# Softmax attention on one Trainium2 core: product in halves, scores three items ahead, and a value projection moved

### What does this kernel compute?

```python
# second block: 8 heads of 64, weights chosen by a router
q, k, v = x @ wq, x @ wk, x @ wv                 # (625, 512), by head
scores = einsum('bhqd,bhkd->bhqk', q, k) / sqrt(d_k)
out = einsum('bhqk,bhkd->bhqd', softmax(scores), v) ; x = x + out @ wo
# third block: linear attention beside the message passing of the edges
q = softmax(x @ Wq.T + bq); k = softmax(x @ Wk.T + bk); v = x @ Wv.T + bv   # over the features of a head
context = einsum('bhtd,bhte->bhde', k, v)
out = einsum('bhtd,bhde->bhte', q, context) * D_inv + q
x = x + gnn(x, src, dst, ...) + out @ Wp.T + bp
```

### Which lines change?

The list of attention becomes one step an item. A step computes the score of item i, transposes item i-3, and has half of a product where its tiles are there: the first half of the query columns in the step that transposes the head's fourth tile, the second half in the step that transposes the next head's first tile. Scores use two pairs of PSUM banks in turn, transposes and half products the other two in turn. The three units of `v1` go into the first three steps. GpSimd and ScalarE split L1_q behind the attention items and no longer ahead of them. In the third block `v2` comes ahead of `qT2` on all engines, and VectorE's split of its weights one turn of its loop earlier.

```diff
-LAG = 2
+LAG = 3
+def attention_step(i):
+    turned = i - LAG
+    parts = []
+    if i < len(TILES):
+        parts.append(("v1", i))
+    if i < ITEMS:
+        parts.append(("score", i))
+    if 0 <= turned < ITEMS:
+        parts.append(("probT", turned))
+    if turned > 0 and turned % T == T - 2:
+        parts.append(("attn", turned // T * 2))
+    if turned > 0 and turned % T == 0:
+        parts.append(("attn", turned // T * 2 - 1))
+    return parts
+ATTENTION = [part for i in range(ATTENTION_STEPS) for part in attention_step(i)]
-... ("k2", 3), ("qT2", T), ("v2", 3), ("kv2", 1) ...
+... ("k2", 3), ("v2", 3), ("qT2", T), ("kv2", 1) ...
+TURNED_OR_ATTN = [u for u in ATTENTION if u[0] in ("probT", "attn")]
+for n in range(ITEMS):
+    SLOT[("score", n)] = SLOT[("score", 0)] ^ (n % 2 * 2)
+for n, u in enumerate(TURNED_OR_ATTN):
+    SLOT[u] = SLOT[("score", 0)] ^ (1 + n % 2 * 2)
...
# GpSimd (and ScalarE's weight_upper likewise)
             split_weight(WEIGHT["F_o"])
-            split_weight(WEIGHT["L1_q"])
             for i in range(ITEMS):
                 pool.wait_ge(rinv_ready, i + 1)
...
+            split_weight(WEIGHT["L1_q"])
...
# VectorE: negmax(i), rinv(i - 1), then the parts of step i - 1
-                _, head, turned = attention_steps(i - 1)
-                if head is not None: ...
-                if turned is not None: ...
+                for part, n in attention_step(i - 1) if i else ():
+                    if part == "v1": ...
+                    if part == "attn": ...
+                    if part == "probT": ...
...
-                if n == 5:
+                if n == 4:
                     split_weight(WEIGHT["L1_v"])
...
# TensorE
-            node_rows("v1", WEIGHT["F_v"])
-            pe.wait_ge(pt_padded, 1)
...
-                    if item == 0:
-                        wait_drained(pe, ("k1", K - 1))
+                    if item % (2 * T) == 0:
+                        wait_drained(pe, ("k1", head // 2))
...
+                if part == "v1":
+                    row_unit("v1", WEIGHT["F_v"], n, (XTh, XTl), None, None)
                 if part == "attn":
-                    wait_drained(pe, ("probT", T * head + T - 1))
-                    for h in range(2):
-                        queries = slice(h * HN, (h + 1) * HN)
-                        for t in range(T):
-                            ins = product(slot(u)[:, h, 0:HN], ...)
+                    wait_drained(pe, ("probT", T * head + (T - 1 if h else 2)))
+                    for t in range(T):
+                        ins = product(slot(u)[:, 0, 0:HN], ...)
...
             node_rows("k2", WEIGHT["L1_k"])
+            node_rows("v2", WEIGHT["L1_v"])
             wait_drained(pe, ("q2", 2))
             transposes("qT2", None, QS)
-            node_rows("v2", WEIGHT["L1_v"])
```

More of the change, by code:

```diff
@@ L75 @@
 UNITS += [(s + "0", i) for s, i in CONTEXT_AND_ROWS]
-LAG = 2
-UNITS += [("mean", 0), ("hidden", 0), ("logits", 0)] + [(s, i) for s, n in (("xt1", T), ("q1", K), ("k1", K), ("v1", 3)) for i in range(n)]
+LAG = 3
+UNITS += [("mean", 0), ("hidden", 0), ("logits", 0)] + [(s, i) for s, n in (("xt1", T), ("q1", K), ("k1", K)) for i in range(n)]
 ITEMS = HEADS * T
[L82 to L97, removed]
+ATTENTION_STEPS = ITEMS + LAG + 1
+def attention_step(i):
[13 more added lines that the diff above has]
+ATTENTION = [part for i in range(ATTENTION_STEPS) for part in attention_step(i)]
 UNITS += ATTENTION
 UNITS += [("proj1", i) for i in range(3)]
-UNITS += [(s, i) for s, n in (("xt2", T), ("hn", 2), ("q2", 3), ("k2", 3), ("qT2", T), ("v2", 3), ("kv2", 1)) for i in range(n)]
+UNITS += [(s, i) for s, n in (("xt2", T), ("hn", 2), ("q2", 3), ("k2", 3), ("v2", 3), ("qT2", T), ("kv2", 1)) for i in range(n)]
 UNITS += [(s + "2", i) for s, i in CONTEXT] + [("proj2", i) for i in range(3)]
@@ L960, in _ @@
             weight_upper(WEIGHT["F_o"])
[L961 to L965, removed]
             for part, n in ATTENTION:
@@ L974, in _ @@
                                  accum_out=rowsum[:, item:item + 1]).then_inc(drained_s, 1)
+                if part == "v1":
+                    u, tiles = ("v1", n), TILES[n]
+                    wait_filled(u)
+                    upper(u, VFh[:, tiles[0]:tiles[-1] + 1], slot(u)[0:P, 0:len(tiles), :])
                 if part == "attn":
-                    head = n
-                    u, o = ("attn", head), 64 * (head % 2)
+                    head, h = n // 2, n % 2
+                    u, o = ("attn", n), 64 * (head % 2)
                     wait_filled(u)
-                    upper(u, halves(XTh[o:o + 64, head // 2]), slot(u)[o:o + 64, :, 0:HN])
+                    upper(u, halves(XTh[o:o + 64, head // 2])[:, h], slot(u)[o:o + 64, 0, 0:HN])
                 if part == "probT":
@@ L985, in _ @@
                     upper(u, PTh[:, 4, c], slot(u)[0:P, 1, 0:P])
+            weight_upper(WEIGHT["L1_q"])
             layer_std(2)
@@ L1009, in _ @@
             weight_upper(WEIGHT["L1_p"])
[L1010 to L1013, removed]
             n_full[0] += 3
@@ L1022, in _ @@
                       by_pair(full2[0:P, i, 0:len(tiles) * D].rearrange("p (t d) -> p t d", d=D)))
+            for j in range(T):
+                u = ("qT2", j)
+                wait_filled(u)
+                upper(u, Q2h[:, :, tile_columns(j)], slot(u)[:, 0, 0:K * P].rearrange("p (k n) -> p k n", k=K))
             blocks_upper("2", KV2h, bd2_zeroed)
@@ L1394, in _ @@
                 ins.then_inc(drained_v, 1)
-            for m, tiles in enumerate(TILES):
-                u, j = ("v1", m), slice(tiles[0], tiles[-1] + 1)
-                rest(u, VFl[:, j], slot(u)[0:P, 0:len(tiles), :], VFh[:, j])
             v.memset(PTh[:, :, N:NT].bitcast(F32), 0.0)
             v.memset(PTl[:, :, N:NT].bitcast(F32), 0.0).then_inc(pt_padded, 1)
-            for i in range(ITEMS + LAG + 2):
+            for i in range(ATTENTION_STEPS + 1):
                 if i < ITEMS:
@@ L1409, in _ @@
                     v.reciprocal(rinv[:, n:n + 1], rowsum[:, n:n + 1]).then_inc(rinv_ready, 1)
-                _, head, turned = attention_steps(i - 1)
[L1412 to L1420, removed]
+                for part, n in attention_step(i - 1) if i else ():
+                    u = (part, n)
+                    if part == "v1":
+                        j = slice(TILES[n][0], TILES[n][-1] + 1)
+                        rest(u, VFl[:, j], slot(u)[0:P, 0:len(TILES[n]), :], VFh[:, j])
+                    if part == "attn":
+                        head, h = n // 2, n % 2
+                        o = 64 * (head % 2)
+                        rest(u, halves(XTl[o:o + 64, head // 2])[:, h], slot(u)[o:o + 64, 0, 0:HN], halves(XTh[o:o + 64, head // 2])[:, h])
+                    if part == "probT":
+                        c = tile_columns(n % T)
+                        dve.wait_ge(upper_ready, splits(u))
+                        v.tensor_tensor(PTl[:, 0:4, c], slot(u)[0:P, 0, 0:4 * P].rearrange("p (k n) -> p k n", k=4),
+                                        PTh[:, 0:4, c].bitcast(F32), ALU.subtract)
+                        rest(u, PTl[:, 4, c], slot(u)[0:P, 1, 0:P], PTh[:, 4, c])
             for m, tiles in enumerate(TILES):
@@ L1496, in _ @@
             v.memset(V2l[:, :, :, 2 * DH:VW].bitcast(F32), 0.0).then_inc(v_padded, 1)
-            for j in range(T):
-                u, c = ("qT2", j), tile_columns(j)
-                rest(u, Q2l[:, :, c], slot(u)[:, 0, 0:K * P].rearrange("p (k n) -> p k n", k=K), Q2h[:, :, c])
             dve.wait_ge(rows2_loaded, 2 * LANDED)
@@ L1508, in _ @@
             split_weight(WEIGHT["L1_p"])
+            for j in range(T):
+                u, c = ("qT2", j), tile_columns(j)
+                rest(u, Q2l[:, :, c], slot(u)[:, 0, 0:K * P].rearrange("p (k n) -> p k n", k=K), Q2h[:, :, c])
             blocks_rest("2", KV2h, KV2l, bd2_zeroed)
@@ L1921, in _ @@
                     finish(ins)
+                if part == "v1":
+                    row_unit("v1", WEIGHT["F_v"], n, (XTh, XTl), None, None)
                 if part == "attn":
-                    head = n
-                    u, c = ("attn", head), slice(head // 2 * 128, head // 2 * 128 + 128)
+                    head, h = n // 2, n % 2
+                    u, c, queries = ("attn", n), slice(head // 2 * 128, head // 2 * 128 + 128), slice(h * HN, (h + 1) * HN)
                     begin(u)
-                    wait_drained(pe, ("probT", T * head + T - 1))
-                    for h in range(2):
-                        queries = slice(h * HN, (h + 1) * HN)
-                        for t in range(T):
-                            ins = product(slot(u)[:, h, 0:HN], (VFh[:, t, c], VFl[:, t, c]), (PTh[:, t, queries], PTl[:, t, queries]),
-                                          t == 0, t == T - 1)
+                    if n == 0:
+                        pe.wait_ge(pt_padded, 1)
+                    wait_drained(pe, ("probT", T * head + (T - 1 if h else 2)))
```

(5 more changed lines are left out.)

### What did one profiled run look like?

The page is one execution under the profiler, slowest core; times in us unless marked ns, Lnnn a source line. Parts: engine busy times, 40 slices in busy tenths (PEclk is TensorE's granted clock), DMA queues, the critical chain, the costliest instruction groups (busy, mean ns, idle before and its releaser), DMA issues.

```text
span 2604.4 us, 34428 instructions
## 1 busy us (share of the span) xinstructions
PE 2438.6 (94%) x11600; PEld 2040.8 (78%) x11600; DVE 1810.0 (69%) x2653; ACT 935.9 (36%) x1144; POOL 1651.5 (63%) x722
## 2 busy tenths in 40 slices
PE   6989978886899669999999999999999999999999
PEld 6878867775899567777777877777777777877777
DVE  8974235646698758777777777777777777777775
ACT  3731226622499542222233222332222322223221
POOL 0033313227888846777777777777777777777773
PEclk9998879987799869999999999999999999999999
DMA  3024010021433211122221212212122121221211
GB/s 77 16 77 154 17 65 17 1 71 33 118 91 92 63 38 65 65 97 72 89 97 64 97 71 90 97 64 97 70 91 97 64 97 69 92 97 64 97 65 36
DMA packets 49889, 190.90 MB, mean 73 GB/s; under 512 B 13300, under 2 KB 17911, under 8 KB 33444
## 3 DMA queue, kind: packets, MB, share of 16 engines
q1 hardware_dynamic: 35728, 177.90, 19.6%
q0 software_dynamic: 13200, 10.75, 1.9%
q10 hardware_dynamic: 900, 1.44, 0.2%
HBM read 177.54 MB, written 12.35 MB: 73 GB/s over the span
## 4 chain that ended last, share of the span: by engine, by line
PE 84%; DVE 9%; POOL 2%; issue 2%; ACT 2%; DMA 1%; SPq 0%; DVEq 0%; ACTq 0%; POOLq 0%
PE PS L1718 25%; PE PS L1720 25%; PE PS L1719 25%; PE PS L1982 3%; PE PS L1983 2%; PE PS L1796 2%; POOL gatW L752 1%; DVE hotS L1157 1%; DVE hotD L1158 1%; DVE negmax L1404 1%; DMA fil<-filters 1%; DVE XN L1121 0%; DVE XTl L1130 0%; PE PS L1940 0%; DVE PTl L1418 0%
## 5 line engine op out<-in xcount | busy, mean ns | idle before, releaser
L1668 DVE SCALAR_TENSOR_TENSOR XN<-PS,attn,XN 125x512 f32<-125x512 f32 x1083 | 805.1, 748 | 441.3 <-PE PS L1720 432.8
L787 POOL TENSOR_TENSOR OPl<-TS,OPh 128x1024 fp32r<-128x1024 f32 x256 | 676.6, 2643 | 117.8 <-ACT OPh L1067 117.8
L787 POOL TENSOR_TENSOR OPl<-RAW,OPh 128x1024 fp32r<-128x1024 f32 x192 | 554.6, 2889 | 274.7 <-ACT OPh L1067 274.6
L1718 PE MATMUL PS<-OPh,XTh 128*125 128x512 f32 x1280 | 507.1, 396 | 2.0 <-DVE attn L1622 2.0
L1720 PE MATMUL PS<-OPh,XTl 128*125 128x512 f32 x1280 | 505.7, 395 | 0.0
L1719 PE MATMUL PS<-OPl,XTh 128*125 128x512 f32 x1280 | 503.4, 393 | 0.0
L1067 ACT ACTIVATE OPh<-TS 128x1024 fp32r<-128x1024 f32 x256 | 271.7, 1062 | 529.1 <-PE PS L1720 519.2
L1067 ACT ACTIVATE OPh<-RAW 128x1024 fp32r<-128x1024 f32 x192 | 204.1, 1063 | 580.9 <-PE PS L1720 580.9
L1718 PE MATMUL PS<-OPh,Sh 128*125 128x512 f32 x1024 | 404.8, 395 | 4.2 <-DVE XN L1665 4.2
L1720 PE MATMUL PS<-OPh,Sl 128*125 128x512 f32 x1024 | 403.9, 394 | 0.0
L1719 PE MATMUL PS<-OPl,Sh 128*125 128x512 f32 x1024 | 402.6, 393 | 0.0
(11 more groups left out here) (350 smaller groups left out, 3560.7 us busy)
## 6 DMA issues: line engine op xcount, KB each, us to landing
RAW<-in_values SPq DMA_DIRECT2D x64, 2048.0 KB, 7.5
filters<-filt SPq DMA_DIRECT2D x14, 672.0 KB
fil<-filters SPq DMA_DIRECT2D x11, 840.0 KB
Wraw<-in_ffn SPq DMA_DIRECT2D x4, 1024.0 KB, 5.7
Wraw<-in_L_q SPq DMA_DIRECT2D x2, 1024.0 KB, 5.1
Wraw<-in_L_k SPq DMA_DIRECT2D x2, 1024.0 KB, 8.2
Wraw<-in_L_v SPq DMA_DIRECT2D x2, 1024.0 KB, 7.1
gatW<-nodes,dstI POOLq DMA_INDIRECT x90, 3.7
```

Source lines behind the costliest of these rows:

```text
L787: g.tensor_tensor(OPl[:, j], operand_source(j, parity), OPh[:, j].bitcast(F32), ALU.subtract).then_inc(op_lower, 1)
L1668: v.scalar_tensor_tensor(out=XN[:, t], in0=PS[0:P, bank, :], scalar=w, in1=XN[:, t], op0=ALU.mult, op1=ALU.add).then_inc(v_added, 1)
L1718: mm(dst, lh, rh, start=start, stop=False, skip_group_check=resumed)
```

### What were the times without the change?

| what | value |
|---|---|
| time, median of 3 | 2605.64 us |
| profiled execution, its own time | 2606.16 us |
| its span | 2604.4 us |
| TensorE (PE) busy | 2438.6 us, 94% |
| VectorE (DVE) busy | 1810.0 us, 69% |
| GpSimd (POOL) busy | 1651.5 us, 63% |
| ScalarE (ACT) busy | 935.9 us, 36% |
| mean granted TensorE clock | 0.955 |

### What did the forecast say?

Attention was taken as bound by TensorE and VectorE taking turns: 21 us lost over seven heads, against about 10 us at start and tail and 9.5 in the third block, net about +1, plus 3 for clock: 2610 us, range 2588 to 2634.

### Faster or slower?

The changed kernel takes 2623.13 us (median, 2619.70 to 2632.75), the kernel before beside it 2609.41 us. The medians are 14 us apart.

The account below looks back on a forecast made before the run.

Parts of the forecast that it names:

- slower: Whole kernel: the case that the change makes it slower, given a chance of 0.38.
- no change: Whole kernel: the case that its time stays within 0.3%, given a chance of 0.37.
- A head at full clock: Attention: one head takes 16.75 us, 3 us more than now, so about 21 us over seven heads.
- two half products: Attention, one head: TensorE's two half products at 2.3 us each, 4.6 us of the 16.75.
- the score behind each: Attention, one head: a score behind each half product, 0.75 us each, 1.5 us together.
- twice transposes and a score: Attention, one head: transposes and a score, on which VectorE waits, twice at 1.45 us, 2.9 us together.
- the five items of VectorE: Attention, one head: five VectorE items at 1.55 us each, 7.75 us.
- The clock: Attention: TensorE, busy only two thirds of a head, may run at a lower clock; 3 us put in.
- Start and tail: Attention's ends: start fills during the value projection, about 8 us gained; tail ends in half a product, about 2 us.
- The third block: Third block: value projection comes before the gathers need it, so GpSimd's wait goes, 9.5 us gained.
- The other side: Attention: VectorE catches up during the halves, heads fall to about 12 us; with the 9.5 us, kernel 2578 us.
- The price: Whole kernel: the 2578 us put on the case that VectorE catches up while the halves run.

### Why was the prediction right, and where it was off?

The measured time, 2623 us, lies in the range of 2588 to 2634 us but 13 us above the 2610 us called likeliest, and the prediction gave slower only 0.38, one hundredth more than no change. From the 2606 us known then it forecast a rise of 4 us; measured against the kernel before beside it it was 14 us by the medians and 19 us by the ratio. The mechanism was forecast, that VectorE and TensorE take turns in attention and lose more there than the rest of the change gains; the sizes of its terms were not all right.

The main cause of the slowdown is that behind each half product the program placed a score, then its maximum, and only then the low part that TensorE waits for, so that VectorE and TensorE take turns twice a head. A head of attention went from 13.7 to 17.6 us at full clock. Moving each half product behind the next step's score in the list that TensorE and ScalarE follow, with nothing else changed, brought a head at full clock to 12.4 to 12.6 us and the kernel from 1.0073 of the time before to 0.9916. Putting low parts and rounding first on VectorE and ScalarE, with TensorE's list left as it was, brought a head to 12.3 us and the kernel to 0.9893. Both kept the halves, the lag of three items and the own bank pairs, so none of these costs the time by itself; the order does. Within the changed order the own pairs had a share of about 1.1 us a head (17.6 to 16.5 us without them), and the second turn a share of about 2 us (about 15.5 us at full clock with the product undivided, an estimate).

**A head at full clock, forecast 16.75 us: the step that was mis-sized.** It measured 17.6. One head of the trace, from 446.10 to 463.80 us, took 17.70 us and can be laid beside the sum. The two half products took 4.5 us (forecast 4.6), the score behind each together 1.6 (forecast 1.5), twice transposes and a score 2.85 (forecast 2.9). The term that was too small is the five items of VectorE, 8.8 us in place of 7.75. The sum took 1.55 us for each, the distance of two maxima while VectorE has always something ready. Where TensorE waits for the low part, an item took longer from its maximum to what TensorE or VectorE began next: 1.70 us from the maximum at 449.14 to the transposes at 450.84, and 1.93 us from the one at 452.26 to the half product at 454.19; the five were 1.70, 1.93, 1.70, 1.69 and 1.79 us. Over seven heads the sum had 21 us; at full clock they would have lost 29 us (seven times 17.6, less the 94.2 us of before).

**The clock, forecast 3 us.** Three of seven heads ran at a lower granted clock (0.91, 0.74 and 0.75) and took 18.5, 19.8 and 20.7 us; above 17.6 each, that is 6 us. The direction was right, the size half. The low clock came with the idle time of the order: with the order mended in either way, the granted clock over the products of attention was 0.98 and 1.00. No run here sets the clock by itself, so whether idle time is all of its cause stays open; but the four heads at full clock show that the turns cost 17.6 us without it. It can hide gains. With the bank pairs given out in turn, the seven heads took 9.2 us less, and yet the kernel took 2622 us: the stretches ahead of and behind them took 6.0 us more, at granted clocks of 0.84 and 0.69 where the changed kernel had 0.94 and 1.00, and the third block another 2.7 us. The Trainium skill (TensorE: Matmul & The Clock Gate, section "A second HAM failure mode: psum-queue depth-cycling") tells of short idles between groups of matmuls that make the clock swing between its two levels. The run with the product left undivided agrees: behind an idle of 1.87 us the granted clock within one product was 1.00, then 0.50, and its matmuls stood 0.44 and then 0.79 us apart. But four heads of the changed kernel with idles of up to 1.74 us kept 1.00.

**Start and tail, forecast 10 us gained.** The start gained 5.5 us, where 8 were forecast, and the tail 0.7, where 2 were forecast: the last two half products each wait for VectorE, and the output projection waits for the second. The tail of before had moreover run at a granted clock of 0.66, its last product in 6.97 us where 4.29 is usual, and the tail after ran at 1.00; at one clock, the new tail gained nothing. In the start the last matmuls of the value projection ran slowly, 0.43 us apart, where 0.23 is usual at full clock.

**The third block, forecast 9.5 us gained.** Right: GpSimd's wait of 9.5 us for the value projection is gone, and from the first gather to the end of the sums the kernel takes 10.6 us less. This part of the change made alone gave 2597.75 us, 0.9970 of the time before. GpSimd gathers with hardly a pause, and its gathers, from first to last, took 303.4 us in place of 313.2: the wait counted in full.

**The other side, heads of about 12 us and 2578 us.** It was called possible if VectorE caught up during the halves. It didn't with this order; with the orders of VectorE and ScalarE changed, heads took 12.3 us and the kernel 2578.19 us. The price came out, and what it needed was a different order; that the kernel's time met 2578 us so closely is luck in part: in its trace the seven heads gained 8.2 us where about 12 were meant, and the start 11.5 where 8 were.

A first attempt to mend the order missed in the same way as the change. With only VectorE's order turned round, the kernel stayed at 1.0055 of the time before, as ScalarE still took the exponential ahead of the rounding that VectorE then waited for, and an item took 3.17 us. Its heads ran at granted clocks of 0.84 to 0.91, which may have a share in this. The Trainium skill (PSUM — Partial Sum Buffer, section "Engine vs sequencer instructions") says that the queues of ScalarE, VectorE and GpSimd are strict FIFO; the trace agrees, as far as it can tell: in that run a tile transposed from 462.63 to 463.44 was rounded at 464.10, directly behind the exponential ahead of it in ScalarE's list, which had begun at 463.32 after 1.65 us of waiting for its maximum.

What stays open: 4.4 us between the two traces lie ahead of all that was changed. That stage took 398.5 to 407.4 us in the traces of this study, and no run tells whether the 4.4 us are anything but this spread.

### What carries over to other kernels?

When a long piece is split so that other engines can work beside it, look at what each in-order engine has next in its list at the moment the piece starts: if its next instruction depends on something issued behind the piece, splitting only doubles the number of stops. Issue the input of the next step ahead of the long piece, and check the order on every engine of the chain, since mending one alone moves the wait to the next. Take a loop's period from the chain with its handovers (here 1.7 to 1.9 us an item), not from the distance of instructions in a stretch where the engine never waits (1.55 us).

### What did the runs show of the hardware?

The granted clock fell in the middle of a stage of steady, repeated heads. In the changed kernel four heads ran at 1.00 with waits of TensorE of at most 1.7 us; then the clock fell, to 0.75 over the next head of the same shape, and was 0.91 and 0.74 over the two behind it. With the undivided product and three items of lag each of the full heads took 16.9 to 17.1 us, and the 30 matmuls of each product took 5.8 us from the first start to the last, where the kernel before took 4.3. In one of them the matmuls stood 0.44 us apart for the first 1.1 us behind an idle of 1.9 us, and then 0.79 us. With the half product behind the next score, where TensorE waits 0.7 us ahead of the one shown by its timeline and 0.5 us on average, the clock was 1.00 over all seven heads.
